# Vision tower with attention and experts on one core: a new order of the first loads and weight preparations, and gating and dispatch in parts of 16 and 3 row tiles

### Which function is being tuned?

```python
# token layer, for 128 images of 3 x 168 x 168, C = 256
pe = conv(pixel_values, conv_w, (14, 14))          # 12 x 12 patches, 588 inputs each
red = mean of pe over each 3 x 3 window            # 16 windows an image
q = _ln(red) @ la_wq;  kv = _ln(win) @ la_wkv      # local attention, 9 keys a window
local_out = red + agg @ la_proj_w + la_proj_b
gq = _ln(class_emb) @ ga_wq; gkv = _ln(local_out) @ ga_wkv      # class attention
patch_out = local_out @ mod_w + mod_b
h = concat([cls_tok, patch_out, cls_out])          # 18 tokens an image
h = h + _L0_attn_ref(_layernorm(h))
# experts: E = 16, K = 2, cap = int(LOAD * K * max(1, T / E)) = 2 slots an expert and image
gate_probs = jax.nn.softmax(einsum('btc,ce->bte', x, w_router))
top_k_probs, positions, indices, expert_inputs = vmap(_dispatch)(x, gate_probs)
h_ = silu(expert_inputs @ w_gate) * (expert_inputs @ w_fc);  o = h_ @ w_proj
h = h + sum over k of top_k_probs * o[indices, positions]
```

### What was edited?

The prologue's loads are put in another order: the local attention's weights follow group 0's blocks on the same queue, and group 1's blocks 1 and 2 stand ahead of the class attention's query weight and of the projections. The convolution of group 0's block 1 runs ahead of the weight folding, and the folding of the class attention's weights and the class norm move into group 0's body. Gating, ranking and picks are made for tiles 0 to 15 and for tiles 16 to 18 apart; the second part's small operations alternate with the picks of the first. The dispatch product takes the f32 rows and an f32 `disp` with four buffers (two before), where it took two fp32r parts; GpSimd's subtraction goes. The diff, cut:

```diff
-        disp = sb("disp", [P, 2, E, TI, CAP], F32R)
+        disp = sb("disp", [P, DISPS, E, TI, CAP])
...
             for j in range(NB):
                 load(0, j)
+            sp.dma_start(col_vectors[:, :, :], a["cols"]).then_inc(fold_in, 16)
+            weight(wkv, "la_wkv", fold_in)
+            row("la_ln_kv_g", fold_in)
+            load(1, 0)
             weight(gwkv, "ga_wkv", class_in)
             row("ga_ln_kv_g", class_in)
             weight(router, "w_router", class_in)
-            load(1, 0)
-            weight(wq, "la_wq", late_in)
+            weight(wq, "la_wq", query_in)
+            load(1, 1)
+            load(1, 2)
             weight(gwq, "ga_wq", late_in)
...
-            for g, j in ((1, 1), (1, 2), (2, 0), (2, 1), (2, 2)):
-                load(g, j)
+            for j in range(NB):
+                load(2, j)
...
+                if not tail:
+                    shift_keys(1, gwk_fold)
...
             split_hi(0, 0)
-            act.wait_ge(fold_in, 48)
-            scale_values(wkv, wv_fold, "la_ln_kv_g")
             split_hi(0, 1)
             conv_move(0, 0, 0)
             conv_move(0, 0, 1)
+            split_hi(0, 2)
+            act.wait_ge(fold_in, 48)
+            scale_values(wkv, wv_fold, "la_ln_kv_g")
             shift_keys(0, wk_fold)
-            split_hi(0, 2)
-            act.wait_ge(class_in, 48)
-            scale_values(gwkv, gwv_fold, "ga_ln_kv_g")
             conv_move(0, 0, 2)
             conv_move(0, 0, 3)
             split_hi(1, 0)
             conv_move(0, 0, 4)
             conv_move(0, 0, 5)
-            shift_keys(1, gwk_fold)
+            act.wait_ge(class_in, 48)
+            scale_values(gwkv, gwv_fold, "ga_ln_kv_g")
             split_hi(1, 1)
-            split_hi(1, 2)
             conv_move(1, 1, 0)
             front(0)
             conv_move(1, 1, 1)
             front_keys(0)
+            split_hi(1, 2)
             body(0, 0, tail=False, moved=2)
...
+
+            def exp_gates(lot):
+                lo, hi = LOTS[lot][0], LOTS[lot][-1] + 1
+                act.wait_ge(gate_max, lot + 1)
+                act.activation(gt1[0:R, lo:hi, :], gt1[0:R, lo:hi, :], ACT.Exp).then_inc(gate_exp, 1)
+
+            def dispatched(t):
                 act.wait_ge(disp_done, t + 1)
                 act.activation(xb[:, :, t, :, :], ps[:, t % 4, 0:2 * ES].rearrange("p (m e s) -> p m e s", m=2, e=E),
                                ACT.Copy).then_inc(disp_moved, 1)
-                normal2(t + EARLY_NORMALS)
+
+            act.wait_ge(ln2_done, 1)
+            for t in range(4):
+                normal2(t)
+            exp_gates(0)
+            for t in range(4, LATE):
+                normal2(t)
+            for t in LOTS[0]:
+                dispatched(t)
+                if t == LATE_EXP:
+                    exp_gates(1)
+                if t == LATE_NORMALS:
+                    act.wait_ge(ln2_done, 2)
+                    for late in LOTS[1]:
+                        normal2(late)
+            for t in LOTS[1]:
+                dispatched(t)
...
+                if first:
+                    pe.wait_ge(pre_v, SQ_DONE)
+                    for m in range(2):
+                        last = pe.matmul(ps[:, 7, 1:2], mean_ones[:, :], small[:, 4 + m:5 + m], start=(m == 0), stop=(m == 1))
+                    last.then_inc(pre, 1)
                 pe.wait_ge(dve_main, g * DM + SCORED)
                 pe.transpose(ps[0:TH, 6, 0:TT], score[0:TT, :, :], ident[0:TT, 0:TT]).then_inc(pe_main, 1)
...
             conv_first()
+            conv_part(0, 2 * NPR, 2 * NPR)
             pe.wait_ge(masks_made, MASKS)
             pe.wait_ge(fold_in, 48)
-            turn_keys(0, wkv)
-            value_bias(0, wkv, "la_ln_kv_b")
-            for m in range(2):
-                last = pe.matmul(ps[:, 5, 0:1], mean_ones[:, :], cols["class_emb"][:, m:m + 1],
-                                 start=(m == 0), stop=(m == 1))
-            last.then_inc(pre, 1)
-            conv_part(0, 2 * NPR, 6)
+            turn_keys(5, wkv)
+            value_bias(ps[:, 4, 0:2], wkv, "la_ln_kv_b")
+            pe.wait_ge(values_scaled, 2)
+            value_means(2, wv_fold)
+            conv_part(0, 4 * NPR, 2 * NPR)
             pe.wait_ge(class_in, 48)
-            turn_keys(1, gwkv)
...
-            conv_part(0, 2 * NPR + 6, 6)
-            pe.wait_ge(values_scaled, 4)
...
-            last.then_inc(pre, 1)
-            conv_part(0, 5 * NPR - 6, NPR + 6)
+            turn_keys(7, gwkv)
             turn_window_sums(0, 0)
             conv_part(1, 0, 24)
             turn_red_hat(0)
+            value_bias(ps[:, 6, C:C + 2], gwkv, "ga_ln_kv_b")
+            for m in range(2):
+                pe.matmul(ps[:, 6, C + 2:C + 3], mean_ones[:, :], cols["class_emb"][:, m:m + 1], start=(m == 0), stop=(m == 1))
+            for m in range(2):
+                pe.matmul(ps[:, 6, C + E:C + 2 * E], mean_ones[:, :], router[:, m, :], start=(m == 0), stop=(m == 1))
+            pe.wait_ge(values_scaled, 4)
+            value_means(6, gwv_fold)
             conv_part(1, 24, 6)
-            pe.wait_ge(late_in, 16 * (5 + len(KEPT_ROWS)))
+            pe.wait_ge(query_in, 16)
             queries(0)
...
 
-            pe.wait_ge(p2v, HOT_DONE)
-            pe.matmul(ps[0:R, 4, 0:NT * E], earlier_r[0:R, :], hot[0:R, 0, :, :], start=True, stop=True)
...
-            for t in range(NT):
-                pe.wait_ge(rows_split, t + 1)
+            def rank(lot):
+                lo, hi = LOTS[lot][0], LOTS[lot][-1] + 1
+                pe.wait_ge(hot_made, lot + 1)
+                pe.matmul(ps[0:R, 6, lo * E:hi * E], earlier_r[0:R, :], hot[0:R, 0, lo:hi, :], start=True, stop=True)
+                pe.matmul(ps[0:R, 7, lo * E:hi * E], same_seq_r[0:R, :], hot[0:R, 0, lo:hi, :], start=True, stop=False)
+                pe.matmul(ps[0:R, 7, lo * E:hi * E], earlier_r[0:R, :], hot[0:R, 1, lo:hi, :], start=False, stop=True)\
+                    .then_inc(ranked, 1)
+
+            def dispatch(t):
+                pe.wait_ge(n_made, t + 1)
...
                     pe.wait_ge(disp_moved, t - 3)
                 for m in range(2):
-                    for n, first_part in ((n_hi[0:R, t, P * m:P * m + P], True),
-                                          (n_lo[0:R, t % LO_SLOTS, P * m:P * m + P], False)):
-                        last = pe.matmul(ps[:, t % 4, ES * m:ES * m + ES], n, disp[0:R, t % 2, :, :, :],
-                                         start=first_part, stop=not first_part)
+                    last = pe.matmul(ps[:, t % 4, ES * m:ES * m + ES], n_rows[0:R, t, P * m:P * m + P],
+                                     disp[0:R, t % DISPS, :, :, :], start=True, stop=True)
                 last.then_inc(disp_done, 1)
 
+            for lot in range(2):
+                rank(lot)
+                for t in LOTS[lot]:
+                    dispatch(t)
...
             split_lo(0, 0)
             dve.wait_ge(masks_made, MASKS)
+            first(dve.tensor_copy(earlier_r[:, :], earlier[:, :]))
+            first(dve.tensor_copy(same_seq_r[:, :], same_seq[:, :]))
+            split_lo(0, 1)
+            window_sums(0, 0, 0)
+            window_sums(0, 0, 1)
+            split_lo(0, 2)
             dve.wait_ge(fold_in, 48)
             dve.wait_ge(pre, 1)
-            fold_keys(0, wk_fold, "la_ln_kv_g")
+            fold_keys(0, 5, wk_fold, "la_ln_kv_g")
             assert made == KEYS_FOLDED[0]
-            split_lo(0, 1)
-            split_lo(0, 2)
-            dve.wait_ge(class_in, 48)
-            dve.wait_ge(pre, 5)
-            center_values(0, wv_fold)
+            dve.wait_ge(pre, 2)
+            center_values(0, 2, wv_fold)
             first(dve.tensor_copy(v_bias[:, :], ps[:, 4, 0:2]))
-            dve.wait_ge(pre_v, made)
-            fold_keys(1, gwk_fold, "ga_ln_kv_g")
-            assert made == KEYS_FOLDED[1]
-            first(dve.tensor_copy(gv_bias[:, :], ps[:, 4, 2:4]))
...
+            def class_weights_fold():
+
...
+                fold_keys(1, 7, gwk_fold, "ga_ln_kv_g")
...
+                first(dve.tensor_tensor(small[:, 4:6], small[:, 2:4], small[:, 2:4], ALU.mult))
+                assert made == SQ_DONE, made
+                center_values(1, 6, gwv_fold)
...
                         tail_local(g - 1, 1 - slot)
+                    if not tail and t == 1:
+                        class_weights_fold()
                     if not nxt and t == 1:
...
                 sums(0)
                 sums(1)
+                if not tail:
+                    class_norm()
...
                     front(g + 1, beside_front)
 
...
-            for t in LOTS[1]:
-                add(t)
...
+            def pick(t):
+                if t >= DISPS:
+                    dve.wait_ge(disp_done, t - DISPS + 1)
+                per_slot(disp, take, t, t % DISPS, disp_made)
+
+            def gate(lot, settled, until_exp):
...
```

(205 more changed lines are left out.)

96 lines of the change are left out of this document (24 added, 72 removed).

### What does the profiler show before the change?

How to read it: one execution, slowest core, us unless ns; L and a number is a source line. 1 busy time by engine, 2 the same in 40 slices (tenths; PEclk the granted TensorE clock), 3 DMA queues, 4 the chain that set the end, 5 groups by cost and what they waited for, 6 DMA issues and landing times.

```text
span 742.4 us, 15843 instructions
## 1 busy us (share of the span) xinstructions
PE 670.8 (90%) x5229; PEld 621.7 (84%) x5229; DVE 490.4 (66%) x1590; ACT 382.3 (52%) x793; POOL 294.0 (40%) x217
## 2 busy tenths in 40 slices
PE   2888899999999999999999999999998576189998
PEld 2778799999999999999999999999987455078877
DVE  3585676858677685868668586866776467851156
ACT  2354555555556555555655555565343454673443
POOL 2002644654546564453656445365300344340000
PEclk9799999999999999999999999999999998689999
DMA  9854072442516244251715335170022007400012
GB/s 251 246 163 126 1 205 69 134 124 75 156 42 198 55 143 118 80 143 55 198 39 158 101 97 137 61 198 9 1 74 56 21 16 209 132 1 1 0 48 81
DMA packets 56649, 74.67 MB, mean 101 GB/s; under 512 B 5203, under 2 KB 54055, under 8 KB 56615
## 3 DMA queue, kind: packets, MB, share of 16 engines
q1 hardware_dynamic: 55239, 72.80, 34.9%
q10 hardware_dynamic: 1376, 1.42, 0.7%
HBM read 69.34 MB, written 4.85 MB: 100 GB/s over the span
## 4 chain that ended last, share of the span: by engine, by line
PE 83%; DVE 10%; ACT 2%; DMA 2%; issue 1%; POOL 1%; ACTq 0%; DVEq 0%; POOLq 0%; SPq 0%
PE ps L824 30%; PE ps L983 9%; PE ps L1013 9%; PE ps L975 5%; PE ps L1262 4%; PE ps L865 3%; PE ps L889 2%; PE ps L1305 2%; PE ps L850 2%; PE ps L878 2%; PE ps L1274 2%; PE ps L1180 2%; PE ps L900 2%; PE ps L1286 1%; DMA w_conv<-in_conv_w 1%
## 5 line engine op out<-in xcount | busy, mean ns | idle before, releaser
L467 POOL TENSOR_TENSOR x_lo<-x_raw,x_hi 128x1512 fp32r<-128x1512 f32 (+1 forms) x43 | 149.9, 3486 | 264.9 <-DVE patch L1514 107.3
L824 PE MATMUL ps<-x_hi,w_hi 128*128 128x378 f32 (+1 forms) x564 | 177.7, 359 | 6.2 <-DVE x_hi L1368 3.3
L824 PE MATMUL ps<-x_lo,w_hi 128*128 128x378 f32 (+1 forms) x376 | 129.4, 344 | 0.0
L824 PE MATMUL ps<-x_hi,w_lo 128*128 128x378 f32 (+1 forms) x376 | 129.2, 344 | 0.0
L824 PEld LDWEIGHTS ps<-x_hi,w_hi 128*128 128x128 f32 x564 | 104.5, 192 | 8.5 <-DVE x_hi L1368 3.9
L1610 DVE BATCH_NORM_STATS2 stats<-tok 126x6 f32<-126x256 f32 x160 | 63.1, 420 | 50.5 <-ACT tok L619 50.5
L983 PE MATMUL ps<-qk,pe_t 128*126 128x112 f32 x640 | 82.4, 271 | 0.0
L1013 PE MATMUL ps<-spread,tok 126*128 126x112 f32 (+1 forms) x640 | 77.7, 276 | 2.8 <-DVE spread L1668 2.8
L1013 PEld LDWEIGHTS ps<-spread,tok 126*128 126x128 f32 x640 | 73.8, 192 | 5.8 <-DVE spread L1668 5.6
L983 PEld LDWEIGHTS ps<-qk,pe_t 128*126 128x126 f32 x640 | 76.7, 190 | 0.0
L563 ACT ACTIVATE pe_t<-ps 128x378 f32<-128x378 f32 (+1 forms) x96 | 46.2, 482 | 59.0 <-PE ps L824 59.0
(11 more groups left out here) (295 smaller groups left out, 1219.7 us busy)
## 6 DMA issues: line engine op xcount, KB each, us to landing
x_raw<-in_x SPq DMA_DIRECT2D x32, 756.0 KB
x_raw<-in_x SPq DMA_DIRECT2D x16, 792.0 KB
x_raw<-in_x SPq DMA_DIRECT2D x64, 94.5 KB
x_raw<-in_x SPq DMA_DIRECT2D x32, 112.2 KB
x_raw<-in_x SPq DMA_DIRECT2D x32, 99.0 KB
h_rows<-tower_rows SPq DMA_DIRECT2D x18, 127.0 KB
out_rows<-y_rows SPq DMA_DIRECT2D x18, 126.0 KB
tower_rows<-patch SPq DMA_DIRECT2D x16, 129.0 KB
```

Source lines behind the costliest of these rows:

```text
L467: pool.tensor_tensor(x_lo[:, 0:KFULL, c:c + n], x_raw[:, 0:KFULL, c:c + n], x_hi[:, 0:KFULL, c:c + n].bitcast(F32), ALU.subtract).then_inc ...
L824: mm = pe.matmul(ps[:, m, 0:w], wt[:, k, P * m:P * m + P], xt[:, k, c:c + w], start=(i == 0), stop=(i == NPR - 1))
```

### How fast was the old version?

| | |
|---|---|
| time, median of 3 runs | 748.09 us (746.77 to 749.4) |
| profiled execution: time, span | 743.89 us, 742.4 us |
| busy, share of the span | PE 90%, PEld 84%, DVE 66%, ACT 52%, POOL 40% |
| granted TensorE clock, mean | 0.968 |
| chain that ended last | PE 83%, DVE 10%, ACT 2%, DMA 2%, issue 1%, POOL 1% |

### What was expected?

The prediction took the group loop as bound by TensorE (over 90% busy in nearly every slice) and left alone. Prologue 4 us less and dispatch 3 more: 748.1 - 4 + 3 = 747.1 us, range 742.5 to 752.

### What happened to the run time?

Change in run time: +0.65%.

The change makes the kernel slower: 750.72 us median against 746.59 us in the same series (20 runs each), ratio 1.0065 with a 95% interval of 1.0051 to 1.008.

A forecast was written before the change was run, and what follows sets the result against it.

The forecast's parts named there:

- The sum of the dispatch: Dispatch stage: earlier first block, dearer f32 products and late gate together make the last eviction land about 3 us later.
- The first part starts early: Dispatch: first part's gating covers 16 of 19 tiles, starts before the last adds; first dispatch block about 2 us earlier.
- The f32 product: Dispatch: two plain f32 products a tile instead of four fp32r ones, 0.75 us a tile, twice that at the lower clock.
- The late gap: Dispatch: late gate's small operations, interleaved with picks that wait for TensorE, end some 3.5 us after tile 15.
- way to slower: Clock still falls in the prologue and the late gate's gap lowers it in the experts' products: 752 us; slower 0.26.
- the prologue's 4 us less: Prologue and first group's body: gaps and clock gain, class work returning in the body costs about 4; 4 us less.
- 6 of gaps: Prologue: TensorE's idle gaps of 3.34 and 3.38 us nearly gone, about 6 us.
- 2 of clock: Prologue: if the clock holds in a shorter gap, up to 4 us gained, counted as 2.
- the class work in the body: First group's body: fold (3.3 us, some 2 fitting into token waits) and class norm (3 us) cost about 4.

### Why the forecast of a small gain was wrong

**The main cause.** The kernel got 0.65% slower through the late part of the dispatch: tiles 16 to 18 are gated, ranked and picked so late that TensorE waits for them and then runs at the lower clock. With the new gating and dispatch alone the ratio was 1.0065, as for the whole change; with the new prologue alone it was 1.0005 (0.9985 to 1.0024). With the same gating and dispatch, but 16 buffers for the picks and the late ranks and the late exponential each two tiles earlier, it was 0.9997 (0.9967 to 1.0027). The earlier start of the dispatch and its dearer product cancel in the traces (3.0 us less, 3.1 more); what is left is the late part.

**The sum of the dispatch, as measured by the traces.** The forecast was 3 us; the two stages from the last mixes to the experts took 40.7 us where they had taken 35.6, which is 5.1 us more.
- The first part starts early, forecast as 2 us: right, and more. The first dispatch product comes 3.0 us sooner after the last mixes (17.5 for 20.5). With the f32 product alone it came 1.1 us sooner, as VectorE's gating no longer runs beside GpSimd's subtractions (the product with `rank_w` took 0.48 us and not 0.80); splitting the gating gave the other 1.9 us.
- The f32 product, forecast at 0.75 us a tile and twice that at the lower clock: right. Twelve tiles took 11.84 us, some of them at the lower clock. With the f32 product alone, gating unsplit, the dispatch stretch grew from 15.1 to 18.2 us. At the full clock a tile took about 0.75 us for its two f32 products, 0.38 us for one, and in the kernel before 0.45 us for its four fp32r products, whose starts are 0.11 us apart. The Trainium skill, page "FP8 and Floating Point Precision", section "TensorE Precision Notes", says that true FP32 goes through the array in four passes. The traces agree that it is dearer, and show 3.3 times the fp32r product here.
- The late gap, forecast as 3.5 us after tile 15: right in size (tile 15's products end at 664.86, tile 16's begin at 668.17, 3.3 us). The picks of the early tiles wait for TensorE to free one of four buffers, and the late small operations stand between these picks, so the last early pick ends at 662.14, only 2.7 us before tile 15 does, and the rest of the late chain starts there.
- What was missed is the clock. Behind this gap, in which TensorE idled 1.07 and 1.74 us with the late ranks in between, the granted clock was 0.58 (668 to 672 us), after 1.00 (664 to 668). The last three tiles took 4.21 us for 12 instructions. With 16 buffers, behind one idle stretch of 1.73 us, the clock stayed at 1.00 and they took 2.51 us. That is 1.7 us more. So the traces give -3.0 + 3.1 + 3.3 + 1.7 = 5.1 us. The forecast had named such a fall only as a part of its way to slower, and later, in the experts' products, where it didn't happen (3.83 us for the first 16 instructions, as before).

**The step that failed: the prologue's 4 us less.** The forecast was 8 us gained ahead of group 0's body (6 of gaps, 2 of clock) and 4 us lost in it. The gain was even larger, 9.6 us with the new prologue alone: the two gaps gave about 6, and the clock held at 1.00 where it had been 0.68. The loss in the body was 10.2 us (9.8 with the whole change), and the timed difference is none. So the prologue's share is 0 and not 4 less, and the term that was mis-sized is the class work in the body, 4 us forecast and 10 measured. It was priced by VectorE's own durations where nothing ran beside it: 3.3 us for the fold, 2 of them hidden, and 3 us for the norm. VectorE's scores, its softmax, and TensorE's wait for the convolution's result, before:

```profile
60.70 0.63 PE L975 MATMUL ps<-ident,pe_t 128*126 128x128 f32 x4 [0.92 <-DVE qk L1481]
...
73.61 0.24 DVE L1642 TENSOR_TENSOR score<-score,rstd 126x80 f32<-126x80 f32 x1
...
74.72 0.27 DVE L1651 TENSOR_REDUCE soft_max<-ps 80x14 f32<-80x126 f32 x1
...
76.07 0.44 PE L824 MATMUL ps<-x_hi,w_hi 128*128 128x378 f32 x1 [1.69 <-ACT pe_t L563]
```

And after, where the body begins at 51.34:

```profile
66.38 0.24 DVE L1656 TENSOR_TENSOR score<-score,rstd 126x80 f32<-126x80 f32 x1
...
73.84 0.28 DVE L1667 TENSOR_REDUCE soft_max<-ps 80x14 f32<-80x126 f32 x1
...
74.47 0.31 ACT L639 ACTIVATE soft<-soft 80x126 f32<-80x126 f32 x1 [11.90 <-DVE soft L1669]
74.69 0.46 ACT L559 ACTIVATE pe_t<-ps 128x378 f32<-128x378 f32 x1
```

In the body after:
- from its start to the scores it is 2.1 us longer (15.0 for 12.9), with the fold in this stretch;
- the norm stands between the scores and the softmax, which are 7.5 us apart and were 1.1: 6.4 us more. It took 6.4 us (67.5 to 73.9) and not 3, as three of its one-column operations stood still beside GpSimd's split of the next block, 3.5 us in all. Ahead of the body, with GpSimd idle, it took 2.9 us;
- both delay the softmax, and ScalarE's move of the convolution's result stands behind the softmax's exponential in ScalarE's order. So TensorE couldn't convolve on, and idled 8.04 us, where it had idled 1.69;
- behind this wait TensorE runs at the lower clock: 0.56 granted over 75.2 to 78.5 us, where the kernel before had 1.00 over 70 to 90. From the softmax to the body's end it is 1.3 us longer (20.4 for 19.1), which makes 9.8 in all. The Trainium skill, page "TensorE: Matmul & The Clock Gate", section "What's actually happening", says that the throttled clock is the default and activity releases it. This trace agrees: the granted clock was 0.56 over 67 to 75 us, with TensorE idle, and 1.00 over 80 to 90 us, with its products running.

With the fold and the norm put ahead of the body, beside VectorE's preparation of the first group's queries, the kernel took 742.42 us, ratio 0.9952 (0.9927 to 0.9977), and no wait in the body was over 1.84 us. So the new order of loads and the earlier convolution are worth about 0.5%, and the place of the class work took all of it. What the fold and the norm cost apart is read from the trace alone, as they were moved together.

**The sum.** Forecast: 4 less and 3 more. Measured by runs: 0.05% more (interval of 0.15% less to 0.24% more) for the prologue and 0.65% more for the dispatch. The way to slower had been put at 752 us, near the measured 750.72, but by luck: neither of its halves happened, as the clock held at 1.00 in the prologue and the experts' products ran as before.

**What stays open.** How much the f32 product costs by itself: the traces say 2 us net of the earlier start, the timed ratio 1.0006 (0.9985 to 1.0028) neither shows nor excludes it. In the first stages of the loop after the change, 1.7 us more than before went, for the most part, to a second stretch at the lower clock; with the prologue alone the loop took 536.5 us as before, and the other kernels, with the same loop, took 535.5 to 539.5 us, so it isn't put down to the change. No run has both repairs together, the class work ahead of the body and the late ranks early.

### What carries over to other kernels?

Work that leaves a chain ahead of a loop has to be priced where it lands: with what runs beside it on GpSimd, and with every engine whose program order stands behind it. When a stage is split in an early and a late part, follow the late part from its last input to its first product: if its small operations wait for buffers that the bottleneck frees, it may not be ready when the bottleneck is. Here 16 buffers for 4, with the late ranks and the late exponential two tiles earlier, were worth the whole loss (ratio 1.0065 to 0.9997).

### What did the runs show of the hardware?

VectorE's operations of a single column, 0.17 us long, took 2.20, 0.93 and 0.87 us beside GpSimd's splits. VectorE and GpSimd after, timelines (start, length, line, operation):

```profile
67.86 0.15 DVE L1326 TENSOR_SCALAR small<-newton 128x1 int32<-128x1 int32 x1
68.04 2.20 DVE L1329 TENSOR_TENSOR newton<-small 128x1 f32<-128x1 f32 x1
70.28 0.16 DVE L1331 SCALAR_TENSOR_TENSOR newton<-newton,small 128x1 f32<-128x1 f32 x1
70.47 0.93 DVE L1333 SCALAR_TENSOR_TENSOR small<-newton,small 128x1 f32<-128x1 f32 x1
...
71.63 0.87 DVE L1331 SCALAR_TENSOR_TENSOR newton<-newton,small 128x1 f32<-128x1 f32 x1
```

```profile
66.70 3.52 POOL L470 TENSOR_TENSOR x_lo<-x_raw,x_hi 128x1584 fp32r<-128x1584 f32 x1 [8.45 <-DVE score L1656]
70.37 1.01 POOL L474 TENSOR_TENSOR x_hi<-x_raw,x_hi 64x396 fp32r<-64x396 f32 x1
71.46 1.02 POOL L477 TENSOR_TENSOR x_hi<-x_raw,x_hi 32x396 fp32r<-32x396 f32 x1
```

Each of the three ends within 0.02 us of GpSimd's instruction (68.04 + 2.20 and 66.70 + 3.52; 70.47 + 0.93 and 70.37 + 1.01; 71.63 + 0.87 and 71.46 + 1.02); an operation with one tensor input (67.86) took 0.15 us in the middle of GpSimd's first instruction, and one with two (70.28) took 0.16 us in the pause between GpSimd's first and second. The Trainium skill, page "SBUF — State Buffer", section "SBUF: two separate sides", says that the port pair which VectorE and GpSimd share is an exclusive lock for the whole instruction, and that VectorE's operations with two SBUF inputs are among those that take it, against a GpSimd operation that reads SBUF. The trace agrees with the three waits above, and shows that it holds for inputs of one column, and where both inputs are the same tile (68.04).

The granted clock fell once more well after the wait that had lowered it. After the change TensorE was back at 1.00 over 80 to 90 us, and the only idle in the lines below is 0.79 us, but the two groups from 95.27 on run at little more than half the pace of the one at 98.50 (the four of L981 take 1.06 us and then 0.65, the eight of L989 take 1.88 us, and 1.03 at the body's start; the granted clock over 95 to 98 us was 0.53):

```profile
94.24 1.23 PE L895 MATMUL ps<-agg_t,proj 128*128 128x128 f32 x8 [0.79 <-DVE row_class_emb L1453]
95.27 1.06 PE L981 MATMUL ps<-ident,pe_t 128*126 128x128 f32 x4
96.12 1.88 PE L989 MATMUL ps<-qk,pe_t 128*126 128x112 f32 x8
...
98.50 0.65 PE L981 MATMUL ps<-ident,pe_t 128*126 128x128 f32 x4
```
